# Latents and heads of an attention layer, by pairs of sequences and by groups of four

## The diff under test

Latents are made for a group of four sequences. Queries and keys stand in one matrix (rows 0 to 63 and 64 to 127, 276 columns); the values of the two pairs go to rows 0 to 63 and 64 to 127 of 138 further columns, by two column tiles of the array. Heads are two steps: in even iterations queries and keys of the next group, from the two row halves, into banks 0, 1 and 2, 3; in odd iterations its values, from the two row halves, into banks 0 and 1. The copies out take a group at once, and latents come in odd iterations only. The buffer of latents is single.

```diff
             def latents_out(g):
+                act.wait_ge(lat_mm, g + 1)
+                if g > 0:
+                    act.wait_ge(v_mm, g)
+                act.copy(lat[:, :], ps[:, 5, 0:GN + PN]).then_inc(lat_cp, 1)
...
+                q_in = ps[:, 0:2, 0:GN].rearrange("p f (s t) -> p f s t", t=T)
+                slot = 2 * g % RING
+                to = qpair[:, slot:slot + 2, :, :, :, :].rearrange("p r s f h q -> p f (r s) h q")
                 for h in range(2):
-                    act.activation(qpair[:, j % RING, :, :, h, :].rearrange("p s f q -> p f s q"), q_in[:, :, :, 0:QM],
-                                   ACT.Identity, scale=parity[:, h:h + 1])
+                    act.activation(to[:, :, :, h, :], q_in[:, :, :, 0:QM], ACT.Identity, scale=parity[:, h:h + 1])
...
+                act.copy(vz[:, slot:slot + 2, :, :].rearrange("p r n (u d) -> p (r n) u d", d=HD)[:, :, 0:4:3, :],
+                         ps[0:T, 0:2, :].rearrange("p r (n h d) -> p (r n) h d", h=2, d=HD)).then_inc(v_cp, 1)
...
-                if i + 2 < NPAIR:
-                    queries_out(i + 2)
-                    values_out(i + 2)
+                if i < NPAIR and g + 1 < NG:
+                    (queries_out, values_out)[i % 2](g + 1)
...
-                if i + 3 < NPAIR:
-                    latents_out(i + 3)
+                if i % 2 == 1 and g + 2 < NG:
+                    latents_out(g + 2)
...
-            def latents(j, bank=5):
...
+            def latents(g):
+                pe.wait_ge(xT_done, g + 2)
+                if g > 0:
+                    pe.wait_ge(lat_cp, g)
+                for k in range(KC):
+                    nc.tensor.matmul(ps[:, 5, 0:GN], wlqk[:, k, :], xT[:, k, g * GN:(g + 1) * GN], start=(k == 0),
+                                     stop=(k == KC - 1))
+                for k in range(KC):
+                    for p in range(2):
+                        last = nc.tensor.matmul(ps[p * LAT:(p + 1) * LAT, 5, GN:GN + PN], wlv[:, k, :],
+                                                xT[:, k, (2 * g + p) * PN:(2 * g + p + 1) * PN], start=(k == 0),
+                                                stop=(k == KC - 1), tile_position=(0, p * LAT),
+                                                skip_group_check=True)
                 last.then_inc(lat_mm, 1)
...
-            def heads(j):
...
+            def queries_keys(g):
+                pe.wait_ge(lat_cp, g + 1)
+                if g == 0:
                     pe.wait_ge(h_added, 3)
+                else:
+                    pe.wait_ge(sub_done, 2 * g - 1)
+                for f in range(KC):
+                    q = nc.tensor.matmul(ps[:, f, 0:GN], whq[:, f * P:(f + 1) * P], lat[0:LAT, 0:GN], start=True,
+                                         stop=True)
+                    k = nc.tensor.matmul(ps[:, 2 + f, 0:GN], whk[LAT:P, f * P:(f + 1) * P], lat[LAT:P, 0:GN],
+                                         start=True, stop=True)
+                q.then_inc(q_mm, 1)
+                k.then_inc(k_mm, 1)
+
+            def values(g):
+                if g == 0:
                     pe.wait_ge(q_cp, 1)
+                else:
+                    pe.wait_ge(sub_done, 2 * g)
+                for s in range(2):
+                    for p in range(2):
+                        rows = slice(p * LAT, (p + 1) * LAT)
+                        last = nc.tensor.matmul(ps[0:T, p, s * C:(s + 1) * C],
+                                                lat[rows, GN + s * T:GN + (s + 1) * T], whv[rows, :], start=True,
+                                                stop=True)
+                last.then_inc(v_mm, 1)
...
             def scores(i):
-                pe.wait_ge(q_cp, min(i + 2, NPAIR))
-                pe.wait_ge(k_cp, min(i + 2, NPAIR))
-                pe.wait_ge(v_cp, min(i + 2, NPAIR))
+                pe.wait_ge(q_cp, min(i // 2 + i % 2 + 1, NG))
+                pe.wait_ge(k_cp, min(i // 2 + i % 2 + 1, NG))
+                pe.wait_ge(v_cp, i // 2 + 1)
...
             latents(0)
-            latents(1, 7)
-            heads(0)
+            queries_keys(0)
             transpose_inputs(2)
-            heads(1)
-            latents(2)
+            values(0)
+            latents(1)
...
-                if i + 2 < NPAIR:
-                    heads(i + 2)
+                if i < NPAIR and g + 1 < NG:
+                    (queries_keys, values)[i % 2](g + 1)
...
-                if i + 3 < NPAIR:
-                    latents(i + 3)
+                if i % 2 == 1 and g + 2 < NG:
+                    latents(g + 2)
...
+            def keys_out(g):
+                dve.wait_ge(k_mm, g + 1)
+                slot = 2 * g % RING
+                nc.vector.tensor_copy(kT[:, slot:slot + 2, :, :].rearrange("p r f n -> p f r n"),
+                                      ps[:, 2:4, 0:GN].rearrange("p f (r n) -> p f r n", r=2)).then_inc(k_cp, 1)
...
-                if i + 2 < NPAIR:
-                    keys_out(i + 2)
+                if i % 2 == 0 and g + 1 < NG:
+                    keys_out(g + 1)
```

More of the change, by code:

```diff
@@ L63, with early_fusion @@
 WPK = WDN + C
-def early_fusion(nc, patches, wtok, txt, pos_rows, tok_b, cls_tok, pos_cls, w_lat_qv, w_lat_k, w_heads_q,
+def early_fusion(nc, patches, wtok, txt, pos_rows, tok_b, cls_tok, pos_cls, w_lat_qk, w_lat_v, w_heads_q,
                  w_heads_k, w_heads_v, w_proj, b_proj, cols, w_router, b_router, experts, out):
@@ L91, in early_fusion @@
         vz = sb("vz", [T, RING, 2 * HEADS // 2, 2 * VS])
-        lat = sb("lat", [P, 2, 2 * PN])
+        lat = sb("lat", [P, GN + PN])
         wt = sb("wt", [P, KX, C])
@@ L95, in early_fusion @@
         posb = sb("posb", [P, 2, C])
-        wlqv = sb("wlqv", [P, KC, P])
-        wlk = sb("wlk", [P, KC, P])
+        wlqk = sb("wlqk", [P, KC, P])
+        wlv = sb("wlv", [P, KC, LAT])
         whq = sb("whq", [LAT, C])
-        whk = sb("whk", [LAT, C])
+        whk = sb("whk", [P, C])
         whv = sb("whv", [P, C])
@@ L352, in spread_queries @@
             def spread_queries(g):
-                pool.wait_ge(q_cp, 2 * g + 2)
+                pool.wait_ge(q_cp, g + 1)
                 cols_ = slice(g * G * QL, (g + 1) * G * QL)
@@ L422, in _ @@
             act.dma_start(h0[:, 1, :], txt[0, :, :]).then_inc(l_txt[0], 16)
-            act.dma_start(wlqv[:, :, :], w_lat_qv).then_inc(l_wattn, 16)
-            act.dma_start(wlk[:, :, :], w_lat_k).then_inc(l_wattn, 16)
+            act.dma_start(wlqk[:, :, :], w_lat_qk).then_inc(l_wattn, 16)
+            act.dma_start(wlv[:, :, :], w_lat_v).then_inc(l_wattn, 16)
             act.dma_start(whq[:, :], w_heads_q).then_inc(l_wattn, 16)
-            act.dma_start(whv[LAT:P, :], w_heads_v).then_inc(l_wattn, 16)
-            act.dma_start(whk[:, :], w_heads_k).then_inc(l_wattn, 16)
+            act.dma_start(whk[LAT:P, :], w_heads_k).then_inc(l_wattn, 16)
+            act.dma_start(whv[:, :], w_heads_v).then_inc(l_wattn, 16)
             act.wait_ge(consts, FILLED)
@@ L447, in inputs_out, with latents_out @@
                 last.then_inc(xT_done, 1)
[L449 to L457, removed]
+            def latents_out(g):
+                act.wait_ge(lat_mm, g + 1)
+                if g > 0:
+                    act.wait_ge(v_mm, g)
+                act.copy(lat[:, :], ps[:, 5, 0:GN + PN]).then_inc(lat_cp, 1)
@@ L458, in queries_out @@
+            def queries_out(g):
+                act.wait_ge(q_mm, g + 1)
+                if g == 0:
                     act.wait_ge(parity_done, 2)
-                q_in = ps[:, 0:2, 0:PN].rearrange("p f (s t) -> p f s t", t=T)
+                q_in = ps[:, 0:2, 0:GN].rearrange("p f (s t) -> p f s t", t=T)
+                slot = 2 * g % RING
+                to = qpair[:, slot:slot + 2, :, :, :, :].rearrange("p r s f h q -> p f (r s) h q")
                 for h in range(2):
-                    act.activation(qpair[:, j % RING, :, :, h, :].rearrange("p s f q -> p f s q"), q_in[:, :, :, 0:QM],
-                                   ACT.Identity, scale=parity[:, h:h + 1])
@@ L463, in queries_out, with values_out @@
-                act.activation(q_last[:, :, 2 * j * QL:2 * (j + 1) * QL].rearrange("p f (s t) -> p f s t", t=QL),
+                    act.activation(to[:, :, :, h, :], q_in[:, :, :, 0:QM], ACT.Identity, scale=parity[:, h:h + 1])
+                act.activation(q_last[:, :, g * G * QL:(g + 1) * G * QL].rearrange("p f (s t) -> p f s t", t=QL),
                                q_in[:, :, :, QM:T], ACT.Copy, scale=float(HD) ** -0.5).then_inc(q_cp, 1)
-            def values_out(j):
-                act.wait_ge(v_mm, j + 1)
-                if j == 0:
+            def values_out(g):
+                act.wait_ge(v_mm, g + 1)
+                if g == 0:
@@ L469, in values_out @@
                     act.wait_ge(vz_zero, 1)
[L470 to L473, removed]
+                if g > 1:
+                    act.wait_ge(pv_mm, 2 * (2 * g - 2))
+                slot = 2 * g % RING
```

(35 more changed lines are left out.)

## What the kernel has to compute

```python
h = concatenate([cls, patches @ W.T + b], 1) + pos
h = concatenate([h, txt], 1)                      # 32 x 69 x 256, float32
n = layernorm(h)
q = n @ wq_lat @ wq_heads                         # 256 -> 64 -> 256
k = n @ wk_lat @ wk_heads
v = n @ wv_lat @ wv_heads                         # 16 heads of 16
att = softmax(where(causal, q @ k.T / 4, -inf))
h = h + (att @ v) @ w_proj + b_proj
z = layernorm(h) * g + b
e = argmax(softmax(batchnorm(mean(z, 1)) @ Wr + br))   # one expert per sequence
h = h + gate * (relu(z @ W_down[e] + b_down[e]) @ W_up[e] + b_up[e])
```

## Baseline

| | |
|---|---|
| median of 3 runs | 272.43 us (270.61 to 273.88) |
| profiled execution, its own time | 269.41 us |
| span of its trace | 266.9 us |
| TensorE busy (matmul) | 213.5 us, 80% |
| VectorE busy | 157.1 us, 59% |
| ScalarE busy | 130.1 us, 49% |
| GpSimd busy | 105.5 us, 40% |
| chain that ended last, by engine | PE 61%, DVE 17%, ACT 8%, issue 6% |
| granted clock of TensorE, mean | 0.879 |

### One profiled run, no edit

One profiled execution on the slowest core, in us unless ns is written; L12 is line 12 of the kernel. 1 busy time (PEld: TensorE's weight loads), 2 busy tenths in 40 slices (PEclk: granted clock), 3 DMA queues, 4 the chain that ended last, 5 costly groups with the idle time before them and its releaser, 6 DMA issues.

```text
span 266.9 us, 7029 instructions
## 1 busy us (share of the span) xinstructions
PE 213.5 (80%) x2670; PEld 165.9 (62%) x2670; DVE 157.1 (59%) x360; ACT 130.1 (49%) x301; POOL 105.5 (40%) x284
## 2 busy tenths in 40 slices
PE   3869966999899799899989978888857624999880
PEld 2758855877778678687777867766746412545440
DVE  6470575087547769669668678466562453466550
ACT  0245437274737657567576586754646061233220
POOL 5750266125725573573573672352351000211100
PEclk9986996599679999999999999966965865799997
DMA  6970020007100010010000000000000020012211
GB/s 220 362 264 0 4 80 4 2 14 292 38 15 2 0 39 5 4 27 20 0 22 22 2 17 25 4 18 24 2 20 27 18 44 1 9 65 72 71 66 61
DMA packets 10318, 13.24 MB, mean 50 GB/s; under 512 B 1902, under 2 KB 8494, under 8 KB 10158
## 3 DMA queue, kind: packets, MB, share of 16 engines
q1 hardware_dynamic: 9086, 11.36, 13.2%
q10 hardware_dynamic: 1200, 1.44, 1.7%
HBM read 8.28 MB, written 2.26 MB: 39 GB/s over the span
## 4 chain that ended last, share of the span: by engine, by line
PE 61%; DVE 17%; ACT 8%; issue 6%; DMA 2%; POOL 1%; SPq 1%; DVEq 1%; ACTq 0%
PE ps L642 8%; PE ps L865 7%; PE ps L749 7%; PE ps L612 7%; PE ps L691 7%; DVE mx L961 5%; PE ps L852 5%; ACT prob L481 5%; DVE dif L969 5%; PE ps L684 3%; PE ps L660 3%; PE ps L663 3%; DMA xin<-in_patches 2%; PE ps L722 2%; PE ps L774 2%
## 5 line engine op out<-in xcount | busy, mean ns | idle before, releaser
L368 POOL TENSOR_TENSOR dif<-dif,rc 128x512 f32<-128x512 f32 x32 | 32.9, 1049 | 58.5 <-DVE rc L995 58.5
L481 ACT COPY prob<-ps 64x512 f32<-64x512 f32 x64 | 37.5, 585 | 28.8 <-PE ps L722 27.6
L961 DVE TENSOR_REDUCE mx<-ps 128x16 f32<-128x1024 f32 x16 | 19.6, 1224 | 40.4 <-PE ps L691 40.4
L612 PE MATMUL ps<-wt,xin 128*128 128x256 f32 x108 | 26.6, 401 | 5.1 <-DMA wt<-in_wtok 4.3
L722 PE MATMUL ps<-ident,dif 128*128 128x128 f32 x128 | 21.9, 297 | 6.7 <-ACT prob L481 6.6
L612 PEld LDWEIGHTS ps<-wt,xin 128*128 128x128 f32 x108 | 21.1, 202 | 8.4 <-DMA wt<-in_wtok 4.3
L406 POOL COPY wsel<-wall 128x129 f32 x16 | 5.6, 351 | 49.1 <-DVE gate L1144 22.3
L506 ACT ACTIVATE dif<-dif 128x1024 f32<-128x1024 f32 x16 | 16.9, 1057 | 14.8 <-DVE dif L969 14.8
L749 PE MATMUL ps<-prob,vz 69*32 69x69 f32 x1024 | 23.3, 255 | 0.8 <-ACT prob L490 0.8
L594 ACT ACTIVATE hid<-ps,wsel 64x69 f32<-64x69 f32 x32 | 10.1, 314 | 27.9 <-PE ps L852 27.8
L993 DVE TENSOR_REDUCE total<-dif 128x16 f32<-128x1024 f32 x16 | 19.5, 1217 | 5.7 <-ACT dif L506 5.7
(11 more groups left out here) (169 smaller groups left out, 432.1 us busy)
## 6 DMA issues: line engine op xcount, KB each, us to landing
xin<-in_patches SPq DMA_DIRECT2D x8, 384.0 KB, 5.6
out_rows<-res SPq DMA_DIRECT2D x8, 276.0 KB
res<-h SPq DMA_DIRECT2D x64, 32.0 KB
wall<-in_experts SPq DMA_DIRECT2D x1, 1540.0 KB, 9.0
h<-in_txt SPq DMA_DIRECT2D x7, 128.0 KB, 4.7
wt<-in_wtok ACTq DMA_DIRECT2D x3, 256.0 KB, 3.7
xin<-in_patches SPq DMA_DIRECT2D x3, 128.0 KB, 4.0
posb<-in_pos_rows SPq DMA_DIRECT2D x1, 256.0 KB, 5.2
```

The source lines that it names most:

```text
L368: pool.tensor_tensor(at, at, by.unsqueeze(3).to_broadcast([P, HQ, 2, QM]), ALU.mult).then_inc(norm_done, 1)
L481: act.copy(prob[0:QM, b % PS, f * HH:(f + 1) * HH, 0:QM], ps[f * QM:(f + 1) * QM, 4, :].rearrange("p (h q) -> p h q", q=QM)).then_inc(prob ...
L612: last = nc.tensor.matmul(ps[:, bank, 0:C], xin[:, n % XS, k, :], wt[:, k, :], start=(k == 0), stop=(k == KX - 1))
L961: nc.vector.tensor_reduce(mx[:, :].rearrange("p (r c) -> p r c", r=HQ), ps[:, 0:HQ, 0:4 * QM].rearrange("p r (c k) -> p r c k", k=QM), AX_ ...
```

## Expected

The prediction took a chain through TensorE, with ScalarE and VectorE between steps, to bound the kernel. Savings of 5.2 us over seven groups and about 1.3 us in the prologue summed to 6.5 us, giving 266 us, range 262 to 271.

## Timing with the edit

New time over old: 1.0174, so slower.

The kernel after took 275.7 us (median of 4 runs, 274.66 to 276.33), the kernel before beside it 271.52 us (4 runs, 269.57 to 273.88): a ratio of 1.0174, 95% interval 1.0094 to 1.0255. It is slower, by 4.2 us, where 6.5 us less were forecast. The profiled execution took 276.14 us, its span is 274.4 us.

The account below looks back on a forecast made before the run.

Parts of the forecast that it names:

- The latents leave the even iterations: Even iterations, between weighted values and the next scores' mask: latents paid in full there go away, 1.14 us less each.
- The two query copies fit into the time of transposes and weighted values: ScalarE: two query copies, some 0.65 us each, plus 0.2 us for last rows, 1.5 us, just fit TensorE's 1.70 us.
- Nothing won in the heads: Heads on TensorE: from 1.14 us per iteration to about 1.15 us (queries with keys) and 1.1 us (values).
- 0.4 us more per odd iteration for the latents of four sequences at once: Odd iterations: latents of a group of four estimated at 1.55 us in place of 1.14, 0.4 us more each.
- Latents and heads once in the prologue: Prologue: latents and heads made once instead of twice with copies between, about 1.3 us less.
- the strongest way to the other side: Halves do not overlap: about 5.4 us per group against 4.55, ending at 278 us; slower by over 1% given 0.09.

## Review

### Why the prediction was wrong

The main cause of the 4.2 us is TensorE's granted clock. In the profiled execution of the kernel after, the odd iterations 5, 7 and 9 ran with the clock at half (1.2 GHz) for part of their length, a mean of 0.76, and took 14.14 to 14.15 us; iteration 11, with the same 145 matmul records at a clock of 1.00, took 11.01 us. In the profiled execution of the kernel before these three ran at full clock (2.4 GHz), 10.42 us each. Three times 3.72 us is 11.2 us, and 9.4 us of that (3 x 3.13) is the clock alone; the two spans are 7.5 us apart. The unchanged kernel after, executed again with all odd iterations from 3 to 11 at full clock, took 261.24 us.

The fall comes after waits. In each odd iteration TensorE waits for the standardised inputs and then for ScalarE's copies; in iteration 7 of the kernel after these waits were 1.18 and 0.42 us (timeline of TensorE; in brackets the idle time before and what ended it):

```profile
115.87 0.66 PE L622 MATMUL ps<-ident,xh 128*128 128x128 f32 x4 [1.18 <-DVE xh L945]
116.94 0.55 PE L725 MATMUL ps<-ident,dif_left 104*69 104x104 f32 x4 [0.42 <-ACT prob L483]
```

and in the kernel before, in the same place of iteration 7:

```profile
112.10 0.63 PE L626 MATMUL ps<-ident,xh 128*128 128x128 f32 x4 [0.58 <-DVE xh L951]
113.77 0.55 PE L730 MATMUL ps<-ident,dif_left 104*69 104x104 f32 x4 [1.04 <-ACT prob L481]
```

The waits add up to the same 1.6 us. They are one longer piece and a short one in the kernel after, and the TensorE work of the even iteration ahead of them is 1 us shorter (busy 8.96 against 10.00 us). That this is why more iterations fall is argued, not shown: iteration 11 of the same trace had waits of 1.18 and 0.41 us and kept the clock, and with the 1.14 us of work put back as unread matmuls ten executions still spread from 267.75 to 278.01 us. What is shown is that the clock decides the time. Of ten executions of the kernel after, the six at a mean clock of 0.868 or less took 273.15 to 276.33 us and the four at 0.873 or more took 261.24 to 269.10 us. With unread matmuls put into the wait itself, four executions took 263.50 to 266.65 us, 265.72 us in the median, although TensorE had more to do. The same matmuls took the kernel before to 263.32 us, and of its four times with them (260.91 to 265.60 us) all but the longest lie below every one of its 28 without.

The Trainium skill, in "TensorE: Matmul & The Clock Gate", section "HAM oscillation — how this bites in real kernels", describes a loop in which a wait between bursts of matmuls drops the clock and each next burst starts at half rate. The trace agrees in part: the clock fell in five odd iterations in a row, 1 to 9, at 3.1 us of price each from iteration 3 on. But there the wait is for a DMA, here for VectorE and ScalarE, and here the burst behind the wait starts at full clock: in iteration 7 the granted clock was 1.00 from 116 to 117 us, 0.97 in the next microsecond and 0.50 from 118 us on. The section "What's actually happening" of the same page of the Trainium skill says that the window in which the activity is watched is free-running and does not start again with the kernel. That fits with one kernel that lost all of the odd iterations 1 to 9 in one execution and none from 3 on in another; no run here shows the monitor itself.

The steps of the prediction:

- The latents leave the even iterations, 1.14 us each: right in kind, less in size. An even iteration in the middle of the loop went from 10.64 to 9.60 us, and the seven together from 70.81 to 64.60 us, 6.2 us less where seven times 1.14 us are 8.0.
- The two query copies fit into the time of transposes and weighted values: right in even iterations 4 to 10. They take 684 ns each, 650 were estimated, and the next mask starts the moment the weighted values end. In iterations 0, 2 and 12 it did not fit: the mask waited 1.65, 0.34 and 0.82 us for the copies. Iteration 12, whose chain of waits runs through these copies, went only from 8.50 to 8.32 us.
- Nothing won in the heads, 1.15 us for queries with keys and 1.1 us for values: right, 1.13 us for queries and keys, 1.02 us for the values.
- 0.4 us more per odd iteration for the latents of four sequences at once: mis-sized. At full clock it is 0.6 us (10.42 to 11.02), since the latents take 1.13 + 0.62 = 1.75 us and not 1.55.
- Latents and heads once in the prologue, 1.3 us less: wrong in sign, and of the written terms the most wrong. From the first latents to the first maxima it took 13.42 us, before 10.88 us. The sum counted TensorE's work and not ScalarE's order: the second latents waited 1.65 us for a copy of inputs that stood behind a 1.01 us copy of values. With those two swapped it took 10.99 us, which is no gain on the kernel before either. The clock has a part in these figures, since each of these three traces ran the first latents largely at half clock; the same steps of the kernel after took 11.26 us at full clock in another run. For the kernel before I estimate 8.8 us at full clock: with unread matmuls in its loop the stretch took 10.06 us, of which the sixteen records of the first latents were 3.57 us, and 2 x 1.14 us is what they take at full clock.
- What turned the outcome from even to slower is a step that was not written: every duration of TensorE was taken from a stretch at a granted clock of 1.00, and the sum took for granted that the change leaves the clock there. With the terms as measured, seven even iterations (-6.2 us), six odd ones at full clock (+3.6 us) and the prologue (+2.5 us, and as much by the two figures for full clock above) come to about zero, where -6.5 us were forecast. So of the 10.7 us between forecast and result some 6.4 us are these sizes, 3.8 us of them the prologue and 2.6 us the loop, and the rest, some 4.2 us, is the clock. With the unread matmuls in the waits of both kernels the one after took 265.72 us and the one before 263.32 us, with overlapping ranges.
- As the strongest way to the other side, halves that do not overlap, 278 us: the side was right and the reason wrong, so that 275.7 us came near it is chance. The halves overlap: the eight records of the values' latents, 138 columns each, take 0.62 us together at full clock, where eight of 138 columns one after the other took 1.14 us before.

How firm the slower result is: the four executions behind the ratio had mean clocks of 0.852 to 0.863. With the six that followed, the kernel after has ten times from 261.24 to 276.33 us, median 273.9; the kernel before has 28 beside all runs, from 265.29 to 276.92 us, median 273.0. Of these, the six later ones of the kernel after had a median of 269.0 us, and the eleven of the kernel before beside them 273.45 us: the order was the other way. The 4.2 us are four executions in which the clock fell often, and over all of them the two kernels cannot be told apart. Whether the change makes the fall likelier stays open; the two single traces of before and of after do not settle it.

### What to carry to other kernels

Where TensorE is most of the critical chain and waits a microsecond in each round, read the granted clock by iteration before summing durations: a row at 1.00 can take nearly twice as long at 0.50 (the latents' first product here 1.13 and 2.14 us), and work put into a wait can save more than it costs. Time such a kernel in many executions and keep the clock beside each time; a difference of 2% between medians of four can be a matter of which executions were drawn. When a stage is merged, walk through every engine's order in the prologue as well, since one copy that has become longer can stand ahead of the one that the chain needs.

### What was not expected of the hardware

The clock fell with no wait longer than 1.18 us in the odd iteration, and did not fall in another iteration of the same trace with waits of 1.18 and 0.41 us. One kernel, unchanged, took 261.24 us at a mean clock of 0.904 and 276.33 us at 0.857, a spread of 5.8%. Work that nobody reads, put into the waits, made the kernel before 3.7% faster (ratio 0.963, 0.951 to 0.976).
